# Row norms taken by ScalarE's accumulator, and three whole pieces a panel, in two stages of a graph kernel

**Profiler page.** The page is one execution under the profiler, slowest core; times in us unless marked ns, Lnnn a source line. Parts: engine busy times, 40 slices in busy tenths (PEclk is TensorE's granted clock), DMA queues, the critical chain, the costliest instruction groups (busy, mean ns, idle before and its releaser), DMA issues.

```text
span 1619.2 us, 17747 instructions
## 1 busy us (share of the span) xinstructions
PE 1486.0 (92%) x5928; PEld 1032.2 (64%) x5928; DVE 1211.2 (75%) x1520; ACT 740.0 (46%) x564; POOL 292.8 (18%) x326
## 2 busy tenths in 40 slices
PE   0659999979999989799999999999999999999996
PEld 0324456746666645555668888877777677767775
DVE  6888748738999983646777785787867888787776
ACT  0000035636666641321337675766646667464443
POOL 0000000006666537877400000000000000000000
PEclk9979999979999999899999999999999999999999
DMA  9997777838898889799789997999979899699992
GB/s 384 420 401 292 293 286 258 306 129 324 343 365 341 351 296 399 273 368 388 256 332 354 370 365 273 375 353 361 377 271 365 326 351 349 255 367 353 346 376 89
DMA packets 84561, 529.53 MB, mean 327 GB/s; under 512 B 12512, under 2 KB 17632, under 8 KB 29856
## 3 DMA queue, kind: packets, MB, share of 16 engines
q1 hardware_dynamic: 61488, 480.28, 76.3%
q10 hardware_dynamic: 14960, 36.18, 5.8%
q0 software_dynamic: 8064, 12.47, 2.6%
HBM read 440.80 MB, written 75.50 MB: 319 GB/s over the span
## 4 chain that ended last, share of the span: by engine, by line
PE 64%; DVE 17%; issue 6%; DMA 4%; POOL 3%; ACT 2%; DVEq 0%; ACTq 0%; SPq 0%; POOLq 0%
PE ps L1227 22%; PE ps L1233 11%; PE ps L1218 11%; PE ps L1256 5%; DVE a_sum L749 3%; PE ps L1409 3%; DVE low L761 2%; POOL gathered L472 2%; PE ps L1411 2%; PE ps L1410 2%; DMA raw<-at 2%; PE ps L1180 2%; DVE chunk_max L1108 2%; DVE low L756 2%; DMA t<-score_rows,chunk_row 1%
## 5 line engine op out<-in xcount | busy, mean ns | idle before, releaser
L761 DVE TENSOR_TENSOR low<-raw,high 128x2048 fp32r<-128x2048 f32 x225 | 505.6, 2288 | 155.1 <-ACT high L499 152.5
L499 ACT ACTIVATE high<-raw 128x2048 fp32r<-128x2048 f32 x225 | 422.6, 1909 | 129.8 <-PE ps L1233 61.3
L1227 PE MATMUL ps<-high,xh 128*128 128x512 f32 x964 | 309.9, 403 | 13.6 <-ACT high L499 8.8
L1227 PE MATMUL ps<-high,xl 128*128 128x512 f32 x964 | 298.2, 391 | 0.0
L1218 PE MATMUL ps<-raw,xh 128*128 128x512 f32 x632 | 278.2, 594 | 1.1 <-ACT scores L704 1.1
L1233 PE MATMUL ps<-low,xh 128*128 128x512 f32 x964 | 260.0, 392 | 8.1 <-DVE low L761 8.1
L1227 PEld LDWEIGHTS ps<-high,xh 128*128 128x128 f32 x964 | 179.3, 189 | 63.7 <-issue 17.3
L1233 PEld LDWEIGHTS ps<-low,xh 128*128 128x128 f32 x964 | 180.7, 188 | 49.9 <-DVE low L761 12.6
L1218 PEld LDWEIGHTS ps<-raw,xh 128*128 128x128 f32 x632 | 119.6, 191 | 138.7 <-issue 135.3
L1227 PEld LDWEIGHTS ps<-high,xl 128*128 128x128 f32 x964 | 181.6, 188 | 38.5
L704 ACT ACTIVATE scores<-ps 128x1024 f32<-128x1024 f32 x128 | 128.8, 1026 | 87.3 <-PE ps L1411 64.4
(11 more groups left out here) (192 smaller groups left out, 1272.2 us busy)
## 6 DMA issues: line engine op xcount, KB each, us to landing
raw<-at SPq DMA_DIRECT2D x388, 1024.0 KB, 6.6
score_rows<-scores SPq DMA_DIRECT2D x31, 2048.0 KB, 6.7
xh<-t ACTq DMA_DIRECT2D x24, 512.0 KB, 7.7
raw_held<-at SPq DMA_DIRECT2D x8, 1024.0 KB, 13.2
xr<-x_in ACTq DMA_DIRECT2D x12, 512.0 KB, 8.8
x_after<-t ACTq DMA_DIRECT2D x12, 512.0 KB, 6.8
xr<-x_after ACTq DMA_DIRECT2D x12, 512.0 KB, 7.9
scaled_rows<-t ACTq DMA_DIRECT2D x4, 512.0 KB, 6.9
```

The source lines that it names most:

```text
L499: act.activation(high[:, q % HI], raw[:, slot_of(s, q)], ACT.Copy).then_inc(hi_ready, 1)
L761: TT(low[:, slot], raw[:, slot], high[:, q % HI].bitcast(F32), ALU.subtract).then_inc(lo_ready, 1)
L1227: mm(acc(p, i * BANK, BANK), x_part[:, at_tile + j, :], chunk(high[:, q % HI, j], i), start=(q, j) == (0, 0) and x_part is xh[b], stop=False)
```

**Starting point.**

| | before |
|---|---|
| median of 3 runs | 1620.44 us (1617.01 to 1622.06) |
| profiled execution, its own time | 1621.05 us |
| its span in the profile | 1619.2 us |
| TensorE busy | 1486.0 us, 92% |
| VectorE busy | 1211.2 us, 75% |
| ScalarE busy | 740.0 us, 46% |
| granted TensorE clock, mean | 0.978 |
| TensorE busy from 1300 to 1380 us (HYPER) | 78.52 of 80 us |
| VectorE, ScalarE busy from 1300 to 1380 us | 66.85, 54.74 of 80 us |

**Computes.**

```
x = layernorm(x + L0(x, adj));  x = layernorm(x + L1(x, adj))
# L2, with W of 128 x 128:
mx  = x @ W
xn, mxn = norm(x), norm(mx)                      # norms along each row of 128
XW  = tanh(mxn / xn * artanh(xn)) * mx / mxn
gamma = 2 / max(1 - sum(XW * XW), 1e-5)
two_mean = (adj @ (gamma * XW)) / clamp_abs(adj @ (gamma - 1))
m   = tanh(0.5 * artanh(norm(two_mean))) * two_mean / norm(two_mean)
AXW = tanh(r * artanh(norm(m))) * m / norm(m)    # r = row sums of adj
u   = relu(logmap0(AXW));  x = layernorm(x + tanh(norm(u)) * u / norm(u))
x = layernorm(x + L3(x, adj))
```

**Modification.** In GCN2's and HYPER's finishing steps, four squares of 128 x 1024 on ScalarE, each followed by a VectorE reduction to 128 x 8 sums, become eight squares of 128 x 128 on ScalarE each, whose accumulator output gives one column of sums; the four reductions are gone. Piece 5 of panels 1 to 3 of both stages, six pieces in all, is split instead of whole.

```diff
-WHOLE = {KNN: tuple(range(9)), GCN1: (), GCN2: (4, 5, 8, 11), HYPER: (4, 5, 8, 11), NORMED: (6, 7, 8)}
+WHOLE = {KNN: tuple(range(9)), GCN1: (), GCN2: (4, 8, 11), HYPER: (4, 8, 11), NORMED: (6, 7, 8)}
...
# ScalarE
+            def squares(name, to, src, column):
+                for k in range(KT):
+                    act.activation(rows(to[:, :])[:, k, :], src[:, k, :], ACT.Square, accum_out=c[:, column, k:k + 1])\
+                       .then_inc(flag(name), 1)
...
                     if q == 4:                       # HYPER
                         act.wait_ge(flag("hyper_den"), p + 1)
-                        act.activation(t1[:, :], e0, ACT.Square).then_inc(flag("hyper_sq"), 1)
+                        squares("hyper_norm", t1, rows(e0), 0)
                     if q == 5:
-                        act.wait_ge(flag("hyper_norm"), p + 1)
+                        act.wait_ge(flag("hyper_norm"), KT * (p + 1))
                         act.activation(c[:, 0, :], c[:, 0, :], ACT.Sqrt).then_inc(flag("hyper_root"), 1)
...
                     if q == 7:
                         act.wait_ge(flag("hyper_u"), p + 1)
-                        act.activation(t0[:, :], t1[:, :], ACT.Square).then_inc(flag("hyper_u_sq"), 1)
+                        squares("hyper_u_norm", t0, rows(t1[:, :]), 0)
...
# VectorE, HYPER
-                        dve.wait_ge(flag("hyper_sq"), p + 1)
-                        dve.tensor_reduce(out=c[:, 0, :], in_=rows(t1[:, :]), op=ALU.add, axis=AX.X)\
-                           .then_inc(flag("hyper_norm"), 1)
...
-                    if q == 7:
-                        dve.wait_ge(flag("hyper_u_sq"), p + 1)
-                        dve.tensor_reduce(out=c[:, 0, :], in_=rows(t0[:, :]), op=ALU.add, axis=AX.X)\
-                           .then_inc(flag("hyper_u_norm"), 1)
```

More of the change, by code:

```diff
@@ L607, in finish @@
                         store_x(s, p)
-                        act.activation(t1[:, :], t2[:, :], ACT.Square).then_inc(flag("gcn2_x_sq"), 1)
+                        squares("gcn2_x_norm", t1, rows(t2[:, :]), 0)
                     if q == 7:
-                        act.wait_ge(flag("gcn2_x_norm"), p + 1)
+                        act.wait_ge(flag("gcn2_x_norm"), KT * (p + 1))
                         act.activation(c[:, 2, :], c[:, 0, :], ACT.Sqrt).then_inc(flag("gcn2_x_root"), 1)
@@ L619, in finish @@
                         act.wait_ge(flag("gcn2_mx"), p + 1)
-                        act.activation(t1[:, :], e0, ACT.Square).then_inc(flag("gcn2_mx_sq"), 1)
+                        squares("gcn2_mx_norm", t1, rows(e0), 1)
                     if q == 11:
-                        act.wait_ge(flag("gcn2_mx_norm"), p + 1)
+                        act.wait_ge(flag("gcn2_mx_norm"), KT * (p + 1))
                         act.activation(c[:, 3, :], c[:, 1, :], ACT.Sqrt).then_inc(flag("gcn2_mx_root"), 1)
@@ L647, in finish @@
                         act.wait_ge(flag("hyper_u"), p + 1)
-                        act.activation(t0[:, :], t1[:, :], ACT.Square).then_inc(flag("hyper_u_sq"), 1)
+                        squares("hyper_u_norm", t0, rows(t1[:, :]), 0)
                     if q == 8:
-                        act.wait_ge(flag("hyper_u_norm"), p + 1)
+                        act.wait_ge(flag("hyper_u_norm"), KT * (p + 1))
                         act.activation(c[:, 0, :], c[:, 0, :], ACT.Sqrt).then_inc(flag("hyper_u_root"), 1)
@@ L949, in finish @@
                         normalise(s, p, t1)
-                    if q == 6:
-                        dve.wait_ge(flag("gcn2_x_sq"), p + 1)
-                        dve.tensor_reduce(out=c[:, 0, :], in_=rows(t1[:, :]), op=ALU.add, axis=AX.X)\
-                           .then_inc(flag("gcn2_x_norm"), 1)
                     if q == 7:
@@ L962, in finish @@
                         mob.link(STT(c[:, 6, :], c[:, 5, :], 0.5, c[:, 6, :], ALU.mult, ALU.mult))
[L963 to L966, removed]
                     if q == 11:
@@ L1326, in finish @@
                     if q == 6:
-                        pe.wait_ge(flag("hyper_norm"), p + 1)
+                        pe.wait_ge(flag("hyper_norm"), KT * (p + 1))
                 if s == NORMED:
```

**Forecast.** TensorE was taken to bound both stages, except HYPER's last three panels, bound by the finishing chain: 4.6 plus 1.5 us is 6.1 a panel, 18 for three, with GCN2 at -2 to +3, forecasting 1637 us, range 1624 to 1648.

**After the run.** Run time stayed within half a per cent, up by 0.50%.

| | before | after |
|---|---|---|
| median of 5 runs each | 1622.06 us (1617.01 to 1627.04) | 1630.36 us (1626.63 to 1632.41) |
| ratio | | 1.0050, 95% interval 1.0028 to 1.0073 |
| profiled execution, its own time and span | 1621.05, 1619.2 us | 1626.63, 1624.8 us |
| TensorE, VectorE, ScalarE busy | 1486.0, 1211.2, 740.0 us | 1488.3, 1205.1, 769.1 us |

What follows compares the result with a forecast made beforehand.

Steps and rivals of the forecast that it cites:

- A split piece costs TensorE less than a whole one: TensorE, both stages: 2.72 us split against 3.44 whole; six pieces give back 4.3 us where TensorE is not held up.
- VectorE's work hardly changes: HYPER's finishing work on VectorE: two reductions of 1.22 us go, one low part of 2.29 us comes.
- The first link of the line: HYPER's finishing chain, first square through the root to VectorE's next links: about 4.6 us later, behind piece 5's two parts.
- The second norm: Later norm in HYPER's finishing chain, no new piece in its way: 3.3 us of squares for about 1.8, some 1.5 more.
- the price of eight accumulating squares: ScalarE, each norm: about 0.31 us per 128 columns plus an estimated 0.1 for reading the accumulator, 3.3 us for eight.
- GCN2 was put at -2 to +3 us: GCN2's panels together: they have some slack, which the same lengthening of the chain uses up.
- The way to the other side: HYPER's chain does not grow, TensorE's 4.3 us come back, 1616 us; faster by over 0.3% had chance 0.10.

**Why the prediction was right, and which of its sizes were wrong.**

The kernel became slower, by 0.5% (1622.06 to 1630.36 us), and that was forecast, by the mechanism that was measured. The forecast of 1637 us stood for some 16.6 us more, about twice the measured 8.3; the range, down to 1624 us, was wide enough to hold the result. The main cause: in the three HYPER panels that lost their fourth whole piece, the finishing line on ScalarE and VectorE, and not TensorE, sets the panel's length: TensorE, which had waited 1.25 to 1.54 us there for a high part, now waited about 3.5 us for a low part. The new low part of 2.29 us on VectorE, and the high part of about 1.9 us ahead of it on ScalarE, lengthen that line. With HYPER's piece 5 made whole again and all else as changed, the three panels fell from 167.43 to 159.78 us together: 7.65 of the 11.04 us by which they had grown; the other 3.39 us are the new squares'. The split alone, put into the kernel before, lengthened them by 6.1 us.

Point by point:

- A split piece costs TensorE less than a whole one, 2.72 against 3.44 us, but this saving counts only where TensorE is not held up: right. GCN2's panels 1 to 3, in which it did not wait, went from 50.0 to 49.3 us. HYPER's, in which it had waited 1.25 to 1.54 us at piece 12, went from 52.1 to 55.8.
- VectorE's work hardly changes: right as a sum (1211.2 to 1205.1 us busy), and of no use. The first reduction (1361.92 to 1363.14) had mostly run beside a table load on ScalarE (1361.52 to 1362.80), so taking it away freed only the 0.37 us that the root had waited for it; the low part of piece 5 stands on it in full.
- The first link of the line was forecast to come 4.6 us later and came 3.3 us later (from 2.93 to 6.22 us after the first square). The second norm was forecast at 1.5 us more and took 0.4 more (3.58 us from its first square to VectorE's next link before, 4.02 after). So the line grew by 3.65 us a panel, not by 6.1, and HYPER's panels by 11.0 us, not by 18.
- The step that was mis-sized in both norms is the price of eight accumulating squares, put at 3.3 us: 0.31 for 128 columns and 0.1 for the accumulator's read, added up. No row of the kernel before shows the 0.1. Measured: 2.01 us for all eight on data from PSUM and 2.46 from SBUF. The mean records of a square (0.29 and 0.30) and of a read (0.22 and 0.19) add to more than that, because each begins before the last one ends. For the first link this is the whole miss of 1.3 us.
- In the second norm two more sizes were off, and they work against each other. The old square and reduction, put at about 1.8 us, took 3.30 (1370.14 to 1373.44), because the reduction stood behind a low part on VectorE. And the table load of 1.28 us, which had run beside that low part, now stands on the line behind the squares; the prediction had left it out.
- GCN2 was put at -2 to +3 us, its gain used up by a longer line. It kept the gain, -1.9 us in its three panels; and HYPER's panel 0, whose finishing steps are GCN2's and which has no new split piece, became 1.0 us shorter, a term that the prediction left out; a wait of TensorE of 0.72 us (to 1235.90) is gone there.
- The way to the other side, that HYPER's line does not grow and TensorE's 4.3 us come back, did not happen. Without the new split in HYPER its squares alone still cost about 1.2 us a panel.

On the overlap, the Trainium skill, page "ScalarE: Activation LUTs", section "What ACT_TABLE_LOAD costs", gives an ACTIVATE with immediate operands 186 ns plus 0.833 ns per column, and an overlap of about 93 ns between ACTIVATEs that stand back to back. The trace agrees on SBUF data: that makes 293 ns for 128 columns, and these squares have a mean record of 296 ns. The page says nothing of the accumulator's read; if the same overlap is taken on either side of it, a pair comes to an estimated 0.30 us, beside 2.46 / 8 = 0.31 measured. On PSUM data a pair took 0.25 us, less than that overlap gives.

A further run corrects the reason given for the slowdown. The prediction saw the harm in the place of piece 5's parts, ahead of the root that the first norm ends in. With piece 11 split instead of piece 5, and all else as changed, the first link came early again (3.80 us after the first square), and yet the panels took 54.7 us, against 53.3 without the new split: TensorE now waited 2.93 us for the low part of piece 11. So the place was the smaller part: moving the split recovered 1.1 of 2.6 us a panel, and the other 1.5 came with one more low part on the line before piece 12, at either of the two places tried.

**What to carry to other kernels.**

Before work is traded from one engine to others, find in each stage the engine line that ends last, not the busiest engine: here the same edit gave back 0.6 us a panel in one stage and cost 3.7 in the next. A whole piece in such a stage is not TensorE time wasted but time in which the other engines work off their line. Taking away an operation that runs beside other work of the line frees little (here 0.37 us of a reduction of 1.22); count only what ends later or earlier on the line.

**What the runs showed of the hardware.**

After TensorE's wait of 3.55 us in the changed kernel its granted clock was at half, by busy time and clock of stretches around it (columns: length; busy time of PE, PEld, DVE, ACT, POOL; then the granted clock, DMA share and GB/s):

```profile
1386.50:1390.90 4.40, 0.95 (x5) 0.45 (x3) 4.21 (x18) 0.21 (x1) 0.00 (x0) 0.92 0.00 0
1391.00:1394.00 3.00, 3.00 (x6) 2.10 (x7) 2.74 (x10) 0.00 (x0) 0.00 (x0) 0.50 0.00 0
1394.00:1397.00 3.00, 3.00 (x4) 1.06 (x4) 2.62 (x3) 1.56 (x1) 0.00 (x0) 0.50 0.77 315
1397.00:1401.00 4.00, 4.00 (x16) 2.73 (x15) 3.61 (x2) 4.00 (x4) 0.00 (x0) 1.00 0.37 113
```

That is the lower level, 1.2 of 2.4 GHz, and the whole piece 11 took 5.66 us by its records instead of 3.59. It hardly cost time here: TensorE next needed the low part of piece 12, which was done at 1399.68, half a microsecond before TensorE came to it (1400.22), and in the two panels before this one it still waited about 0.2 us for that part. With piece 11 split instead of piece 5 the clock fell too, to 0.50 from 1396.30 to 1398.00, after a wait of 2.93 us. With piece 5 split and the old squares, where the waits in this panel were 2.03 and 1.77 us, it stayed at 1.00.
